# Row maxima of the 512-key attention merged in two halves of the heads, with new turn tables for all five engines

### Which function is being tuned?

```python
h = jnp.concatenate([x, latents], axis=1)
q = (latents @ q_w + q_b).reshape(b, k_len, NH, DH)
kv = (h @ kv_w + kv_b).reshape(b, p + k_len, NH, DH, 2)
kmat, v = (kv[..., 0], kv[..., 1])
attn = jnp.einsum('bkhd,bnhd->bhkn', q, kmat) / DH
attn = jnp.where(full_mask[:, None, None, :], attn, -jnp.inf)
attn = jax.nn.softmax(attn.astype(jnp.float32), axis=-1).astype(q.dtype)
attn_out = jnp.einsum('bhkn,bnhd->bkhd', attn, v).reshape(b, k_len, H)
...
```

### Which lines change?

PARTS becomes 2 for `la` as well, so its maxima steps go from A x32, m, M, F to: A2.0.0 to A2.0.15, m2.0, A2.1.0, A2.1.1, M2.0, F2.0, A2.1.2 to A2.1.15, m2.1, M2.1, F2.1 (38 steps where there were 35). The B steps (32 tiles) are parted alike, 16 behind each fold; the first step B of a part waits for the fold of its part. All five tables are replaced.

```diff
-PARTS = (1, 1, 1, 2)
+PARTS = (1, 1, 2, 2)
...
     "PE": (
...
-        "a4 c1 b35 d3 b1 d6 a3 d5 a5 d4 a3 d1 a4 d4 a2 d2 a3 d4 a4 d1 a1 d3 a1 d1 a2 d1 a5 c10 a1 c2 a2 c1 d1 c17  "
-        "a1 c3 a1 c1 a2 c4 a3 c1 a1 c2 a2 c1 a2 c7 a1 b1 a1 c1 b25 c1 b2 a1 b2 d2 a4 c1 d1 a1 d1 a1 b1 d1 a2 b1 d1  "
...
+        "a4 c1 b1 a1 c2 a1 c2 a2 d1 a3 c4 a1 c2 a1 c6 b36 a1 d2 a3 b1 a4 d5 a7 d1 a2 d3 a1 d2 a2 d1 a3 d1 a2 d4 b1  "
+        "a5 d4 a3 d5 a1 c1 d1 c3 d2 c1 d1 a1 c3 a1 d1 c5 d3 a1 c1 d1 c2 a1 c3 a2 c10 d1 c7 a3 c1 a3 c2 a2 c2 a3 c6  "
...
```

The DVE table's piece of the same place, for both:

```diff
-        "c1 b35 d3 b1 d2 a1 d2 c1 a2 d2 a1 c5 d7 c1 a4 d1 c2 a3 c1 a18 c2 d5 c3 a1 c1 d4 c6 d5 c1 a1 c4 d3 a2 c2  "
+        "c5 a1 c1 a1 c2 a1 c1 a3 c1 a6 c1 d1 c2 a1 c7 a1 b5 c1 b2 c1 a1 c1 a2 b1 c1 a1 c2 a1 b29 c1 d2 b1 c2 a4 d4  "
```

### Where does the old version spend its time?

One profiled execution on the slowest core, in us unless ns is written; L12 is line 12 of the kernel. 1 busy time (PEld: TensorE's weight loads), 2 busy tenths in 40 slices (PEclk: granted clock), 3 DMA queues, 4 the chain that ended last, 5 costly groups with the idle time before them and its releaser, 6 DMA issues.

```text
span 1309.8 us, 15659 instructions
## 1 busy us (share of the span) xinstructions
PE 985.1 (75%) x5560; PEld 615.9 (47%) x5560; DVE 851.4 (65%) x2468; ACT 415.8 (32%) x809; POOL 90.8 (7%) x115
## 2 busy tenths in 40 slices
PE   3587667788878577696765776978878886877786
PEld 2244423573457243475552443536714662446664
DVE  3977667429621778788669867772494128878775
ACT  1033113320762177321120330332207622861203
POOL 2001300120001100000020000001100020000000
PEclk9697758996899679898785986868959995897888
DMA  6601720067003500000074006000950042000000
GB/s 218 127 1 65 180 50 1 1 169 178 19 1 70 147 2 2 1 1 1 16 209 98 1 13 137 1 1 5 237 107 18 1 100 53 2 2 1 1 1 16
DMA packets 45117, 73.61 MB, mean 56 GB/s; under 512 B 5920, under 2 KB 36512, under 8 KB 42408
## 3 DMA queue, kind: packets, MB, share of 16 engines
q1 hardware_dynamic: 38752, 48.86, 17.3%
q0 software_dynamic: 6144, 22.29, 5.1%
q10 hardware_dynamic: 144, 1.47, 0.3%
HBM read 58.15 MB, written 14.25 MB: 55 GB/s over the span
## 4 chain that ended last, share of the span: by engine, by line
PE 45%; DVE 29%; issue 9%; ACT 9%; DMA 6%; SPq 1%; POOL 1%; DVEq 0%; POOLq 0%; ACTq 0%
PE psS L800 11%; PE psO L927 7%; DVE psS L1468 5%; PE psB L896 5%; ACT pt L1189 4%; PE psS L807 4%; PE psS L851 3%; PE psS L976 3%; PE psB L909 3%; DVE psB L1520 3%; DVE rmax L1468 2%; DVE stk L1697 2%; DVE psB L1524 2%; PE psS L828 2%; PE psB L912 2%
## 5 line engine op out<-in xcount | busy, mean ns | idle before, releaser
L1189 ACT ACTIVATE pt<-psB 128x512 f32<-128x512 f32 x320 | 185.9, 600 | 352.0 <-PE psB L912 263.3
L1468 DVE CUSTOM_DVE_ANT_0 psS<-psS,pm 128x256 f32<-128x256 f32 (+1 forms) x512 | 232.7, 525 | 42.3 <-PE psS L851 41.5
L851 PE MATMUL psS<-stk 96*128 96x256 bf16 (+1 forms) x640 | 180.7, 396 | 73.7 <-DVE rmax L1468 27.2
L896 PE MATMUL psB<-stk 98*128 98x256 bf16 (+1 forms) x768 | 153.5, 304 | 29.3 <-ACT psB L1201 10.6
L851 PEld LDWEIGHTS psS<-stk 96*128 96x128 bf16 x640 | 61.0, 114 | 179.3 <-DVE rmax L1468 114.9
L800 PE MATMUL psS<-actT,place 128*128 128x256 f32 x448 | 118.8, 420 | 27.9 <-issue 10.2
L927 PE MATMUL psO<-pt,pm 128*32 128x256 f32 x1536 | 114.9, 421 | 20.3 <-ACT oh L1207 15.0
L896 PEld LDWEIGHTS psB<-stk 98*128 98x128 bf16 (+1 forms) x768 | 69.3, 106 | 98.3 <-ACT pt L1189 26.2
L800 PEld LDWEIGHTS psS<-actT,place 128*128 128x128 f32 x448 | 91.8, 211 | 48.7 <-issue 24.0
L1416 DVE TENSOR_TENSOR res<-psS,res 128x512 f32<-128x512 f32 x24 | 16.6, 691 | 144.5 <-PE psS L807 66.1
L703 POOL TENSOR_TENSOR rstd<-veps,mhalf 128x2 f32<-128x2 f32 x28 | 20.0, 715 | 1094.8 <-DVE veps L1400 900.9
(11 more groups left out here) (191 smaller groups left out, 1448.6 us busy)
## 6 DMA issues: line engine op xcount, KB each, us to landing
scr_q<-stk SPq DMA_DIRECT2D x16, 384.0 KB, 3.0
stk<-scr_q SPq DMA_DIRECT2D x16, 384.0 KB
stk<-scr_q SPq DMA_DIRECT2D x16, 256.0 KB
place<-in_W_w POOLq DMA_DIRECT2D x4, 1024.0 KB, 7.6
place<-in_W_m POOLq DMA_DIRECT2D x4, 1024.0 KB, 6.5
stk<-scr_q SPq DMA_DIRECT2D x16, 128.0 KB
place<-in_W_w_qkv POOLq DMA_DIRECT2D x2, 768.0 KB, 5.8
scr_k0la<-stk SPq DMA_DIRECT2D x2, 768.0 KB, 6.5
```

The source lines that it names most:

```text
L851: mm = pe.matmul(t[:, j * keys:j * keys + keys], qs[0:rows, h0 + j, qc * P:qc * P + P], ks[0:rows, (h0 + j) // per, :], start=True, stop=True)
L896: mm = pe.matmul(t[:, j * S:j * S + S], ks[0:full_rows, hh // per, c * P:c * P + P], qs[0:full_rows, hh, :], start=(j == 0 and mode != "ad ...
L1189: act.activation(pt_tile(z, it, a, p, i // 4, i % 4), b_tile(z, it, a, p, i)[:, :], ACT.Exp, bias=bias).then_inc(p_full.sem, 1)
L1468: ins = dve.tensor_tensor_reduce(t, t, madd, 1.0, NEG, ALU.add, ALU.max, z.rmax[:, qc * 32 + h0 + j:qc * 32 + h0 + j + 1])
```

### How fast was the old version?

| | |
|---|---|
| time, median of 3 (range) | 1314.9 us (1310.66 to 1319.76) |
| profiled execution: its own time, span | 1311.57 us, 1309.8 us |
| granted TensorE clock, mean | 0.837 |
| PE busy | 985.1 us (75%) x5560 |
| DVE busy | 851.4 us (65%) x2468 |
| ACT busy | 415.8 us (32%) x809 |
| POOL busy | 90.8 us (7%) x115 |
| chain that ended last | PE 45%, DVE 29%, issue 9%, ACT 9%, DMA 6% |
| ACT idle before L1189 (the exponentials) | 352.0 us |
| DVE busy in L1468 (the row maxima) | 232.7 us in x512, and 89.1 us of reads that overlap them |

### What did the forecast say?

Before the exponentials of the 512-key attention, VectorE's row maxima were taken to bound the kernel. The sum was 1315 - 13 + 4 = 1306 us, shaded to 1304 us, with 1280 to 1326 in 8 cases of 10.

### Faster or slower?

Faster: a run takes 3.1% less time than it did.

| | before | after |
|---|---|---|
| time, median (range) | 1314.4 us (1310.7 to 1319.8, 4 runs) | 1270.3 us (1264.3 to 1277.6, 4 runs) |
| ratio (95% interval) | | 0.9685 (0.9648 to 0.9723) |
| profiled execution: own time, span | 1311.6 us, 1309.8 us | 1264.3 us, 1262.5 us |
| granted TensorE clock in it, mean | 0.837 | 0.862 |

A forecast was written before the change was run, and what follows sets the result against it.

The forecast's parts named there:

- The new tables elsewhere are as likely to close a gap as to open one: In all stages outside the 512-key attention, the replaced order of steps was expected to bring neither gain nor loss.
- the way to 1330 us: In parts the halving doesn't touch, the new order makes an engine wait: 1% or more lost; slower by over 1% 0.20.
- The term of 13 us: In the 512-key attention of both rounds, exponentials start earlier in both streams, counted as 13 us gained.
- the 19 us: In the 512-key attention over two rounds: at most 6.5 us for stream 0 and 3 us for stream 1 in each.
- The term of 4 us: In the 512-key attention, four more chains of negation, split, turn and copy each occupy VectorE about 1 us: 4 us lost.
- Half-clock time: In the row maxima, TensorE runs at half clock; an earlier start may spare some, shading 1306 to 1304 us.

### Why was the prediction wrong?

**What was forecast.** 1304 us (1280 to 1326): 13 us gained by earlier starts of the exponentials of the 512-key attention, 4 us lost to the additional negations and copies, and nothing either way from the new order of all other stages. Measured were 1270.3 us, ratio 0.9685 (0.9648 to 0.9723). The size was four times too small (11 us for 44), and the range too narrow by 10 us. The side was right by luck: the halved attention, from which the gain was forecast, gave 1.3 us over both rounds, and the gain came from elsewhere.

**The step that failed.** "The new tables elsewhere are as likely to close a gap as to open one" was priced at zero. It is the main cause of the outcome: with the 512-key attention put back to whole maxima and its old order, and only the order elsewhere new, the kernel took 1275.6 us for 1311.5 us, ratio 0.971 (0.9664 to 0.9755). The reverse, halves and new order in that attention and the old order elsewhere, took 1315.1 us for 1311.5 us, ratio 1.0025 (1.0000 to 1.0051). So the main cause of the 44 us is the new order of steps outside the halved attention, some 36 us of it. The page before showed room for it: TensorE was idle a quarter of the span, and the chain that ended last was TensorE for 45% and VectorE for 29%. It doesn't show how much of that room an order would win. The prediction named the order only as the way to 1330 us, not as one to 1270.

**The term of 13 us.** This was the gain of earlier exponentials in the 512-key attention, two thirds of 6.5 us for stream 0 and 3 us for stream 1 in each of two rounds. The mechanism was right and its worth was not. In round 0, ScalarE's first exponential came 6.4 us after the start of the last maximum before, and together with it after, as forecast. In round 1 it came 9.5 us before the last maximum, where 8.8 us after it before: that the maxima stand together on TensorE, and the scores can't start earlier, was read from the table of round 0 and holds there only. Counted from the stage's first maximum, the first exponential came 5.5 us earlier in round 0 (20.9 us for 26.4) and 4.7 us earlier in round 1 (24.2 for 28.9). But to the last exponential of both streams the stage went only from 78.7 to 76.1 us in round 0, and in round 1 from 80.4 to 83.5 us. The early start was used up inside the stage: stream 1's first exponential came only 2.6 and 1.3 us earlier (51.0 us after the first maximum for 53.6, and 55.7 for 57.0), and in round 1 its exponentials then took 27.8 us for 23.4, in a stretch into which the new order also draws steps of the MLPs beside it. "About two thirds" of the 19 us was 1.3 us over both attention stretches.

**The term of 4 us.** This was VectorE's work for four more negations and copies. Its busy time rose by 2.5 us in all; small, as forecast.

**Half-clock time.** The prediction shaded 2 us for it. TensorE spent 427 us at the low level before and 348 us after, and 35 of the 47 us between the traces appear as less TensorE busy time. That isn't all a saving of time. The Trainium skill, "TensorE: Matmul & The Clock Gate", section "Terms", puts the penalty at the throttled time times one half at this level; for 79 us less that would be an estimated 39 us. This case's runs of one order show less: in 42 runs of the kernel before, each microsecond less at the low level went with about 0.3 us less time, which would be 24 us between the two traces; and with two idle matmuls put ahead of each maxima tile, 147 us less low clock went with 17 us more time. At a clock of 0.844 the changed kernel had a run of 1274.9 us; the line through the 42 runs gives the kernel before 1306 us there, and its single fastest run, at 0.845, took 1299.4 us. So between 24 and 31 of the 44 us stand at equal clock, on the evidence of one run. How much the clock gives beyond being a sign of a tighter order is left open.

**How the order gains.** Where it could be followed, by letting one stream's short chain pass between the long steps of the other. The clearest place is the first MLP of round 1: before, VectorE waited 19.8 us for stream 0's whole MLP while stream 1's output projection and norm stood behind it; after, they run inside it. That one change, made in the old tables alone, shortened the stretch from 55.5 to 49.2 us, and the kernel from 1313.4 to 1308.3 us, ratio 0.9978 (0.9953 to 1.0002), which isn't clear of no change. The reverse case stood in another kernel, which had the new order only ahead of the 512-key attention: where its tables were joined, stream 1's norm came behind the residual addition of stream 0's second MLP on VectorE instead of ahead of it, TensorE waited 3.4 and 4.3 us for the norm and then ran at its low clock, and this MLP grew from 43.0 to 49.5 us in round 0 and from 41.0 to 47.8 us in round 1. For the other stretches that became shorter the reason was not followed.

No single place carries the 44 us. The new order only ahead of the 512-key attention gave 10 us (0.9931), only behind it 8 us (0.9936), both with the old attention between them 36 us. Of the 18 us between, 13 are the loss at that joint. Whether the rest means that the parts need each other, or is the cost of other joints, stays open.

The Trainium skill, "Perfetto Trace Analysis", section "Optimization Strategy", says that where the most-contended engine changes over time, interleaving those regimes can help. The trace agrees that there are such regimes: in the first MLP of round 1 TensorE is busy 46.5 us of 55.5 and VectorE 17.8, and in the row maxima VectorE is busy 10 us of 10. What moved in the place above is one stream's short chain into the other's MLP.

### What carries over to other kernels?

Where several streams share in-order engines, price a new order of the whole by itself, with a range of some per cent to each side, apart from the local change that it comes with; take engine idle time outside the changed stage as what it may win. An earlier start in a stage is worth only what moves its end over both streams. A table read in one round isn't read for the next. And where pieces of two orders are joined to find where a gain lies, read each stretch and not only the total: a joint can swap two steps and cost more than the piece gives, as here with 13 us against 10.

### What did the hardware show that was not expected?

Over 42 runs, one kernel on the same input varied by 1.3% (1299.4 to 1316.2 us), with the granted clock between 0.845 and 0.830 and the faster runs at the higher clock. 768 idle matmuls lifted the mean clock from 0.837 to 0.895 and left the self attention of round 0 at 130.8 us (130.9 before) and the cross attention of round 1 at 110.6 us (110.1 before), while the whole kernel lost 17 us.
